# Reordering the output stage of a gated cross-attention kernel, and twelve matmuls on a zeroed tile ahead of its first product

## The chip, the cores and the metric

The kernel runs on all 8 cores of one Trainium2 chip. Every core computes 2 of the 16 batch entries with the same program and no exchange between the cores. The metric is the device time in microseconds of the slowest core; lower is better.

## The reference

Per batch entry there are 256 rows of `x` (1024 wide) and 256 rows of context (512 wide). All inputs are float32.

```python
memory_proj    = einsum('bme,de->bmd', memory, W_mem)                 # 256 x 1024
scores         = einsum('bnd,bmd->bnm', x, memory_proj) / sqrt(1024)
attn           = softmax(scores, axis=-1)
memory_context = einsum('bnm,bmd->bnd', attn, memory_proj)            # 256 x 1024
gate  = sigmoid(concat([x, memory_context]) @ W_gate.T + b_gate)      # W_gate 1024 x 2048
fused = x + gate * memory_context
out   = fused * rsqrt(mean(fused**2, axis=-1) + 1e-6) * norm_w
```

## The kernel before, in words

Every float32 operand of a matmul is cut in two: a high part, rounded by ScalarE (`copy`, line 286, or for the first slice by VectorE, line 481), and a low part, the difference, made by VectorE (`low`, line 476). A product is then three matmuls (`three`, high x high, high x low, low x high), all through `mm`, line 713. TensorE's program is, in this order: the projection of the context (four slices of 24 matmuls, accumulated in all 8 PSUM banks, the first slice split in two halves so that it can begin early), transposes, scores, softmax, attention times projection, and the gate.

The gate's matrix product is done by a scheme of seven block products in place of eight (`PRODUCTS`: M1, M7, M2, M6, M4, M5, M3, in TensorE's order). Its blocks are X0, X1 (x of the two entries), Y0, Y1 (the context result), their sums S1 to S4, the weight blocks B11, B21, B22 and their sums T1 to T4. The results leave in nine units (`UNITS`, 0 to 8): units 0 to 5 come from M2, M4 and M5 and additions on VectorE, unit 6 from M3's first product, units 7 and 8 from its second, done in two quarter-wide groups of 24 matmuls with 256 columns.

The order of the work on each engine is written out by hand, with semaphores between the engines. The output stage of one unit runs over three engines. ScalarE makes the sigmoid (`sigmoid`, line 424), VectorE multiplies with the context result (`gate_mem`, line 613) and adds x (`add_x`, line 619), ScalarE squares and sums along the row (`square`, line 429; for the last unit VectorE does it, line 704), POOL adds the sums of a row's units (`mean`, line 274) and, when a row block is complete, raises to the power -1/2 (line 278; line 269 for the last). Then the row block is scaled and multiplied with `norm_w`: in one instruction on VectorE (`scale`, line 624), or, for the first halves of row blocks 0 and 1, with the weighting first on VectorE (`weigh`, line 628) and the scaling on ScalarE (lines 462 and 468). Output transfers are issued by SP (lines 237 to 244) and ScalarE (line 471). G11, P21, P22 and P12 are the tiles that hold the gate of a unit; `row` holds the row blocks.

At the start VectorE sets the tile `ones`, from which POOL builds the identity matrix that the transposes use (`const_done`). SP and ScalarE issue the loads; the first product waits for the high parts of the first slices (`ct_high`, `wt0_high`).

Of the kernel before, what the change touches and what calls it, by code (L numbers as in the profile page):

```python
# [5 lines left out]
F32 = mybir.dt.float32  # L6
# [6 lines left out]
PART = 128  # L13
# [12 lines left out]
SCALE = 1.0 / float(D) ** 0.5  # L26
CHUNK = 2


def build(nc, xt, x, ct, wt, g1, g2, b_gate, norm_w, out):  # L30
# [12 lines left out]
    with ExitStack() as ctx:  # L43
        def sem(name):
            return ctx.enter_context(nc.semaphore(name))
# [4 lines left out]
        def at(name, shape, dtype, kb):  # L50
            return nc.alloc_sbuf_tensor_at(name, shape, dtype, offset=base + int(kb * KB))
# [33 lines left out]
        norm = at("norm", [PART, D], F32, 200)  # L85
        bias = at("bias", [PART, D], F32, 200)
        ident = at("ident", [PART, PART], F32, 204)
        ones = at("ones", [PART, PART], F32, 204.5)
# [49 lines left out]
        HALF = [slice(BANK * h, BANK * h + BANK) for h in range(2)]  # L138
        FOURTH = [slice(256 * c, 256 * c + 256) for c in range(4)]
        MPT_BANK = [[0, 1, 2, 3], [1, 2, 3, 7]]  # L140
# [13 lines left out]
        bias_in, norm_in = sem("bias_in"), sem("norm_in")  # L154
        ones_done, const_done = sem("ones_done"), sem("const_done")
        ct_high, ct_low, wt0_high, wt_high, wt_low = (sem("ct_high"), sem("ct_low"), sem("wt0_high"), sem("wt_high"),
# [30 lines left out]
        def _(sp):  # L187
# [53 lines left out]
            sp.dma_start(out[:, 0, HALF[0]], row[0][:, HALF[0]]).then_inc(out_done, DMA)  # L241
            for c in range(2, 4):
                sp.wait_ge(scaled, 2 + c)
                sp.dma_start(out[:, 1, FOURTH[c]], row[1][:, FOURTH[c]]).then_inc(out_done, DMA)
            sp.wait_ge(out_done, 8 * DMA)

# [37 lines left out]
        def _(act):  # L284
# [137 lines left out]
            def sigmoid(u, src):  # L422
                _, _, g = of_unit(u)
                nc.scalar.activation(g, src, ACT.Sigmoid).then_inc(sig_done, 1)

            def square(u):
                n, cols, g = of_unit(u)
                act.wait_ge(added, u + 1)
                nc.scalar.activation(g, row[n][:, cols], ACT.Square, scale=SCALE,  # L429
                                     accum_out=part[:, u:u + 1]).then_inc(sq_done, 1)  # L430
# [6 lines left out]
            for q in range(2):  # L437
                act.wait_ge(t1_in[q], DMA)
                high_b("T1", q)
            square(0)  # L440
            square(1)
            for q in range(2):
                act.wait_ge(b22_in[q], DMA)
                high_b("B22", q)
            for i in range(2):
                act.wait_ge(product_mm, product_done("M4", i))
                sigmoid(2 + i, bank(V_BANK[i]))
                square(2 + i)
            for i in range(2):
                act.wait_ge(u4_taken, 2 * i + 1)  # L450
                sigmoid(4 + i, P22[:, i, :])
                square(4 + i)

            act.wait_ge(product_mm, product_done("M3", 0))
            sigmoid(6, bank(C12_BANK[0]))
            act.wait_ge(product_mm, product_done("M3", 1))
            sigmoid(7, psum[:, C12_BANK[1], 0:256])
            square(6)
            square(7)
            act.wait_ge(weighted, 2)  # L460
            act.wait_ge(rstd_done, 3)
            nc.scalar.activation(row[0][:, HALF[0]], row[0][:, HALF[0]], ACT.Copy, scale=rstd[:, 0:1]
                                 ).then_inc(act_scaled, 1)
            act.wait_ge(product_mm, product_done("M3", 2))
            sigmoid(8, psum[:, C12_BANK[2], 0:256])
            act.wait_ge(rstd_done, NT)
            for c in range(2):
                nc.scalar.activation(row[1][:, FOURTH[c]], row[1][:, FOURTH[c]], ACT.Copy, scale=rstd[:, 1:2]
                                     ).then_inc(act_scaled, 1)
                act.wait_ge(act_scaled, 2 + c)  # L470
                act.dma_start(out[:, 1, FOURTH[c]], row[1][:, FOURTH[c]]).then_inc(out_done, DMA)

        @block.vector
        def _(dve):
            def low(dst, src, high):
                return nc.vector.tensor_tensor(dst, src, high.bitcast(F32), ALU.subtract)  # L476

            nc.vector.memset(ones[:, :], 1.0).then_inc(ones_done, 1)
            for h in range(2):
# [198 lines left out]
            dve.wait_ge(norm_in, DMA)  # L678
            dve.wait_ge(sq_done, 2)
            for n in range(2):  # L680
                weigh(n, HALF[0])
            gate_mem(4)
            add_x(4)
            for c in range(2):
                dve.wait_ge(product_mm, product_done("M5", 1 + c))
                nc.vector.tensor_tensor(P22[:, 1, QUARTER[c]], psum[:, C12_BANK[1 + c], 0:256], P22[:, 1, QUARTER[c]],
                                        ALU.add).then_inc(u4_taken, 1)
            scale(2, 1, slice(0, D))
            gate_mem(5)
            add_x(5)  # L690
            scale(3, 2, slice(0, D))
            gate_mem(6)
            add_x(6)
            gate_mem(7)
            add_x(7)
# [10 lines left out]
            dve.wait_ge(last_done, 1)  # L706
            for c in range(2, 4):
                scale(1, NT, FOURTH[c])

        @block.tensor  # L710
        def _(pe):
# [8 lines left out]
            def tile_of(n):  # L720
                return slice(PART * n, PART * n + PART)

            pe.wait_ge(ct_high, 1)
            for h in range(2):
# [180 lines left out]
```

## Time and profile before

| | |
|---|---|
| median of 3 runs | 150.01 us (149.76 to 150.65) |
| span of the profiled execution, slowest core (core 1) | 148.0 us |
| spans of the 8 cores | 145.9 to 148.0 us |
| TensorE, ScalarE, VectorE, POOL busy | 89%, 61%, 79%, 7% of the span |
| TensorE matmuls | 696 |
| chain that ended last | VectorE 35%, TensorE 30%, ScalarE 15%, issue 12%, DMA 4% |

The time of the runs is that of the device, the span goes from the first to the last instruction of the profiled execution; no device time of that one execution is listed apart. Spans and times in rows are microseconds from the start of the span, and in rows of the timeline the two first numbers are start and duration. PE is TensorE, DVE is VectorE, ACT is ScalarE; a q behind an engine's name is its sequencer.

### The profile page before, as it was taken

To read this page: it belongs to the slowest core of one execution; us is meant where nothing else is said; L and a number is where in the kernel's file an instruction comes from. 1 tells how busy PE (TensorE), PEld (TensorE's weight loads), DVE (VectorE), ACT (ScalarE), POOL (GpSimd) and SP (SyncE) were. 2 spreads that over 40 slices of the span, in tenths; PEclk is the share of its full clock that TensorE was granted. 3 is DMA by queue.
4 is the path that set the end of the run, shared out by engine and by line. 5 is a ranking of instruction groups with operands and counts; after the bars stand their busy time and mean duration, and the time that the engine had idled before them with its cause. 6 is when DMAs were issued, how large, how long until landed. Compare 5 with 4: busy or idle time off the path is not lost.

```text
span 148.0 us, 1768 instructions; the slowest of 8 cores (145.9 to 148.0 us)
## 1 busy us (share of the span) xinstructions
PE 131.3 (89%) x696; PEld 113.3 (77%) x696; DVE 116.4 (79%) x111; ACT 89.9 (61%) x108; POOL 9.7 (7%) x23
## 2 busy tenths in 40 slices
PE   0099999999999999999999999999999999999500
PEld 0078888898999899888888888888888889889400
DVE  0174864539996897699999999999999988775852
ACT  3143745379956682899797529999750771534332
POOL 1000000000500000000000001200000500122120
PEclk9999999999999999999999999999999999999965
DMA  4899999999999989400008193499999920003334
GB/s 65 226 328 267 330 336 315 331 336 182 281 286 241 221 184 299 173 4 4 0 0 283 46 374 146 71 235 243 271 346 283 309 92 0 0 0 142 142 142 142
DMA packets 6487, 28.41 MB, mean 192 GB/s; under 512 B 720, under 2 KB 1232, under 8 KB 4432
## 3 DMA queue, kind: packets, MB, share of 16 engines
q1 hardware_dynamic: 5472, 23.60, 49.7%
q0 software_dynamic: 576, 4.19, 14.1%
q10 hardware_dynamic: 432, 0.52, 1.7%
q8 instruction: 5, 0.08, 0.2%
q14 instruction: 2, 0.02, 0.0%
HBM read 26.21 MB, written 2.10 MB: 191 GB/s over the span
## 4 chain that ended last, share of the span: by engine, by line
DVE 35%; PE 30%; ACT 15%; issue 12%; DMA 4%; POOL 2%; POOLq 0%; ACTq 0%; DVEq 0%
PE psum L713 28%; DVE T_l L476 9%; DVE T_raw L535 5%; DMA wt_raw<-in_wt 4%; DVE B_l L476 4%; DVE row L619 3%; ACT P L429 2%; ACT T_h L286 2%; PE psum L764 2%; DVE P L613 2%; ACT T_raw L306 2%; DVE mp_l L476 2%; DVE S_raw L600 2%; DVE Y_l L476 1%; DVE S_l L476 1%
## 5 line engine op out<-in xcount | busy, mean ns | idle before, releaser
L713 PE MATMUL psum<-T_h,S_h 128*128 128x512 f32 (+1 forms) x56 | 20.2, 360 | 0.0
L713 PE MATMUL psum<-T_h,S_l 128*128 128x512 f32 (+1 forms) x56 | 20.1, 359 | 0.0
L713 PE MATMUL psum<-T_l,S_h 128*128 128x512 f32 (+1 forms) x56 | 20.1, 359 | 0.0
L713 PE MATMUL psum<-wt_h,ct_h 128*128 128x512 f32 x32 | 13.1, 453 | 7.6 <-DVE wt_h L481 7.6
L476 DVE TENSOR_TENSOR T_l<-T_raw,T_h 128x2048 fp32r<-128x2048 f32 x8 | 18.1, 2288 | 0.9 <-ACT T_h L286 0.8
L476 DVE TENSOR_TENSOR B_l<-B_raw,B_h 128x2048 fp32r<-128x2048 f32 x6 | 13.6, 2290 | 4.2 <-ACT B_h L286 4.2
L286 ACT ACTIVATE T_h<-T_raw 128x2048 fp32r<-128x2048 f32 x8 | 15.3, 1920 | 1.3 <-DMA T_raw<-in_g 1.3
L713 PEld LDWEIGHTS psum<-wt_h,ct_h 128*128 128x128 f32 x32 | 7.0, 222 | 9.0 <-ACT ct_h L286 7.5
L286 ACT ACTIVATE B_h<-B_raw 128x2048 fp32r<-128x2048 f32 x6 | 11.3, 1927 | 2.1 <-DMA B_raw<-in_g 2.1
L713 PEld LDWEIGHTS psum<-T_l,S_h 128*128 128x128 f32 x56 | 10.6, 189 | 1.6
L713 PEld LDWEIGHTS psum<-T_h,S_h 128*128 128x128 f32 x56 | 10.6, 189 | 1.6
L713 PEld LDWEIGHTS psum<-T_h,S_l 128*128 128x128 f32 x56 | 10.6, 189 | 1.6
L713 PE MATMUL psum<-wt_h,ct_l 128*128 128x512 f32 x32 | 11.7, 402 | 0.0
L429 ACT ACTIVATE P<-row 128x512 f32<-128x512 f32 (+1 forms) x6 | 3.6, 598 | 13.1 <-DVE row L619 13.0
L713 PE MATMUL psum<-wt_l,ct_h 128*128 128x512 f32 x32 | 11.3, 389 | 0.0
L286 ACT ACTIVATE S_h<-S_raw 128x2048 fp32r<-128x2048 f32 x4 | 7.6, 1920 | 3.5 <-DVE S_raw L600 3.5
L476 DVE TENSOR_TENSOR S_l<-S_raw,S_h 128x2048 fp32r<-128x2048 f32 x4 | 9.2, 2289 | 0.0
L713 PE MATMUL psum<-mpt_h,X_h 128*128 128x256 f32 x32 | 9.1, 285 | 0.0
L713 PE MATMUL psum<-mpt_l,X_h 128*128 128x256 f32 x32 | 9.0, 283 | 0.0
L713 PE MATMUL psum<-mpt_h,X_l 128*128 128x256 f32 x32 | 9.0, 283 | 0.0
L713 PE MATMUL psum<-B_l,S_h 128*128 128x256 f32 (+1 forms) x24 | 7.7, 319 | 0.0
L713 PE MATMUL psum<-B_h,S_h 128*128 128x256 f32 (+1 forms) x24 | 7.6, 319 | 0.0
(112 smaller groups left out, 326.7 us busy)
## 6 DMA issues: line engine op xcount, KB each, us to landing
B_raw<-in_g SPq DMA_DIRECT2D x6, 1024.0 KB, 15.7
T_raw<-in_g SPq DMA_DIRECT2D x6, 1024.0 KB, 14.2
T_raw<-in_g POOLq DMA_DIRECT2D x4, 1024.0 KB, 12.9
X_raw<-in_xt SPq DMA_DIRECT2D x4, 512.0 KB, 16.1
row<-in_x SPq DMA_DIRECT2D x4, 512.0 KB, 13.0
wt_raw<-in_wt SPq DMA_DIRECT2D x3, 512.0 KB, 11.1
ct_raw<-in_ct SPq DMA_DIRECT2D x4, 256.0 KB, 7.8
S_raw<-in_xt SPq DMA_DIRECT2D x2, 512.0 KB, 4.3
```

Of the source, the lines that this page charges most:

```text
L286: return nc.scalar.activation(dst, src, ACT.Copy)
L306: nc.scalar.activation(block[q][:, :, :], block[q][:, :, :], ACT.Copy, scale=-1.0).then_inc(signal, 1)
L429: nc.scalar.activation(g, row[n][:, cols], ACT.Square, scale=SCALE, accum_out=part[:, u:u + 1]).then_inc(sq_done, 1)
L476: return nc.vector.tensor_tensor(dst, src, high.bitcast(F32), ALU.subtract)
L535: nc.vector.tensor_tensor(out[:, :, :], left[:, :, :], right[:, :, :], op).then_inc(summed, 1)
L600: nc.vector.tensor_tensor(a_raw["S2"][:, four, :], a_raw["Y1"][:, four, :], a_raw["S3"][:, four, :], ALU.subtract).then_inc(summed, 1)
L613: nc.vector.tensor_tensor(g, g, mem[:, n, cols], ALU.mult).then_inc(gm_done, 1)
L619: nc.vector.tensor_tensor(row[n][:, cols], g, row[n][:, cols], ALU.add).then_inc(added, 1)
L713: return nc.tensor.matmul(tile, a, m, start=start, stop=stop, skip_group_check=True)
L764: last = nc.tensor.transpose(psum[:, bk, N * kk + PART * i:N * kk + PART * i + PART], src[:, 2 * b + i, tile_of(CHUNK * j + kk)], ident[:, :])
```

## The change

Two parts. First, a tile `zeros` (128 x 512) is set to zero as VectorE's first instruction, and TensorE does 12 matmuls on it into PSUM bank 7 ahead of the first product. Second, the hand-written orders of the output stage are changed on ScalarE and VectorE: the squares of units 0 and 1 move behind the roundings of B22 and the sigmoids of units 2 and 3; the squares of units 2 to 5 move behind the next sigmoid or two; on VectorE the weighting of row block 1 and the scales of row blocks 2 and 3 come later; and the last row block is scaled and stored in halves of 512 columns, one by each engine, in place of four quarters.

```diff
@@ -25,6 +25,7 @@
 NB, MB = N // PART, M // PART
 SCALE = 1.0 / float(D) ** 0.5
 CHUNK = 2
+WARM = 12
 
 
 def build(nc, xt, x, ct, wt, g1, g2, b_gate, norm_w, out):
@@ -84,6 +85,7 @@
 
         norm = at("norm", [PART, D], F32, 200)
         bias = at("bias", [PART, D], F32, 200)
+        zeros = at("zeros", [PART, BANK], F32R, 196)
         ident = at("ident", [PART, PART], F32, 204)
         ones = at("ones", [PART, PART], F32, 204.5)
         stat = at("stat", [PART, 64], F32, 205)
@@ -136,7 +138,6 @@
-        FOURTH = [slice(256 * c, 256 * c + 256) for c in range(4)]
@@ -152,7 +153,7 @@
         t3_in, t1_in = [sem(f"t3_{q}_in") for q in range(2)], [sem(f"t1_{q}_in") for q in range(2)]
         row_in = [sem(f"row{n}_in") for n in range(NT)]
         bias_in, norm_in = sem("bias_in"), sem("norm_in")
-        ones_done, const_done = sem("ones_done"), sem("const_done")
+        ones_done, const_done, zeros_done = sem("ones_done"), sem("const_done"), sem("zeros_done")
         ct_high, ct_low, wt0_high, wt_high, wt_low = (sem("ct_high"), sem("ct_low"), sem("wt0_high"), sem("wt_high"),
                                                       sem("wt_low"))
         x_high, x_low, b11_high, b11_low = sem("x_high"), sem("x_low"), sem("b11_high"), sem("b11_low")
@@ -239,10 +240,9 @@
             sp.dma_start(out[:, 0, HALF[1]], row[0][:, HALF[1]]).then_inc(out_done, DMA)
             sp.wait_ge(act_scaled, 1)
             sp.dma_start(out[:, 0, HALF[0]], row[0][:, HALF[0]]).then_inc(out_done, DMA)
-            for c in range(2, 4):
-                sp.wait_ge(scaled, 2 + c)
-                sp.dma_start(out[:, 1, FOURTH[c]], row[1][:, FOURTH[c]]).then_inc(out_done, DMA)
-            sp.wait_ge(out_done, 8 * DMA)
+            sp.wait_ge(scaled, 4)
+            sp.dma_start(out[:, 1, HALF[1]], row[1][:, HALF[1]]).then_inc(out_done, DMA)
+            sp.wait_ge(out_done, 6 * DMA)
 
         @block.gpsimd
         def _(pool):
@@ -437,44 +437,50 @@
             for q in range(2):
                 act.wait_ge(t1_in[q], DMA)
                 high_b("T1", q)
-            square(0)
-            square(1)
             for q in range(2):
                 act.wait_ge(b22_in[q], DMA)
                 high_b("B22", q)
             for i in range(2):
                 act.wait_ge(product_mm, product_done("M4", i))
                 sigmoid(2 + i, bank(V_BANK[i]))
-                square(2 + i)
-            for i in range(2):
-                act.wait_ge(u4_taken, 2 * i + 1)
-                sigmoid(4 + i, P22[:, i, :])
-                square(4 + i)
+            square(0)
+            square(1)
+            act.wait_ge(u4_taken, 1)
+            sigmoid(4, P22[:, 0, :])
+            square(2)
+            square(3)
+            act.wait_ge(u4_taken, 3)
+            sigmoid(5, P22[:, 1, :])
+            square(4)
+            square(5)
 
             act.wait_ge(product_mm, product_done("M3", 0))
             sigmoid(6, bank(C12_BANK[0]))
+            square(6)
             act.wait_ge(product_mm, product_done("M3", 1))
             sigmoid(7, psum[:, C12_BANK[1], 0:256])
-            square(6)
             square(7)
-            act.wait_ge(weighted, 2)
-            act.wait_ge(rstd_done, 3)
-            nc.scalar.activation(row[0][:, HALF[0]], row[0][:, HALF[0]], ACT.Copy, scale=rstd[:, 0:1]
-                                 ).then_inc(act_scaled, 1)
+
+            def scale_weighted(n, done):
+
+                act.wait_ge(weighted, n + 1)
+                act.wait_ge(rstd_done, done)
+                nc.scalar.activation(row[n][:, HALF[0]], row[n][:, HALF[0]], ACT.Copy, scale=rstd[:, n:n + 1]
+                                     ).then_inc(act_scaled, 1)
+
+            scale_weighted(0, 3)
             act.wait_ge(product_mm, product_done("M3", 2))
             sigmoid(8, psum[:, C12_BANK[2], 0:256])
-            act.wait_ge(rstd_done, NT)
-            for c in range(2):
-                nc.scalar.activation(row[1][:, FOURTH[c]], row[1][:, FOURTH[c]], ACT.Copy, scale=rstd[:, 1:2]
-                                     ).then_inc(act_scaled, 1)
-                act.wait_ge(act_scaled, 2 + c)
-                act.dma_start(out[:, 1, FOURTH[c]], row[1][:, FOURTH[c]]).then_inc(out_done, DMA)
+            scale_weighted(1, NT)
+            act.wait_ge(act_scaled, 2)
+            act.dma_start(out[:, 1, HALF[0]], row[1][:, HALF[0]]).then_inc(out_done, DMA)
 
         @block.vector
         def _(dve):
             def low(dst, src, high):
                 return nc.vector.tensor_tensor(dst, src, high.bitcast(F32), ALU.subtract)
 
+            nc.vector.memset(zeros[:, :].bitcast(F32), 0.0).then_inc(zeros_done, 1)
             nc.vector.memset(ones[:, :], 1.0).then_inc(ones_done, 1)
             for h in range(2):
                 dve.wait_ge(wt0_in[h], DMA)
@@ -676,21 +682,22 @@
             gate_mem(3)
             add_x(3)
             dve.wait_ge(norm_in, DMA)
-            dve.wait_ge(sq_done, 2)
-            for n in range(2):
-                weigh(n, HALF[0])
-            gate_mem(4)
-            add_x(4)
+            dve.wait_ge(sq_done, 1)
+            weigh(0, HALF[0])
             for c in range(2):
                 dve.wait_ge(product_mm, product_done("M5", 1 + c))
                 nc.vector.tensor_tensor(P22[:, 1, QUARTER[c]], psum[:, C12_BANK[1 + c], 0:256], P22[:, 1, QUARTER[c]],
                                         ALU.add).then_inc(u4_taken, 1)
-            scale(2, 1, slice(0, D))
+            gate_mem(4)
+            add_x(4)
             gate_mem(5)
             add_x(5)
-            scale(3, 2, slice(0, D))
+            dve.wait_ge(sq_done, 2)
+            weigh(1, HALF[0])
+            scale(2, 1, slice(0, D))
             gate_mem(6)
             add_x(6)
+            scale(3, 2, slice(0, D))
             gate_mem(7)
             add_x(7)
 
@@ -704,8 +711,7 @@
             nc.vector.tensor_tensor_reduce(g, row[1][:, cols], row[1][:, cols], 1.0 / float(D), guarded[:, 1:2],
                                            ALU.mult, ALU.add, part[:, LAST:LAST + 1]).then_inc(last_done, 1)
             dve.wait_ge(last_done, 1)
-            for c in range(2, 4):
-                scale(1, NT, FOURTH[c])
+            scale(1, NT, HALF[1])
 
         @block.tensor
         def _(pe):
@@ -720,6 +726,9 @@
             def tile_of(n):
                 return slice(PART * n, PART * n + PART)
 
+            pe.wait_ge(zeros_done, 1)
+            for _ in range(WARM):
+                mm(bank(7), zeros[:, 0:PART], zeros[:, :], start=True, stop=True)
             pe.wait_ge(ct_high, 1)
             for h in range(2):
                 pe.wait_ge(wt0_high, h + 1)
```

How the orders stand against each other. TensorE at the start of the program, before and then changed (`wt` and `ct` are the weight and the context, `_h` and `_l` high and low part):

```order
L713 MATMUL psum<-wt_h,ct_h 128x512 x8
L713 MATMUL psum<-wt_h,ct_l 128x512 x8
L713 MATMUL psum<-wt_l,ct_h 128x512 x8
L713 MATMUL psum<-wt_h,ct_h 128x512
L713 MATMUL psum<-wt_l,ct_h 128x512
```

```order
L719 MATMUL psum<-zeros 128x512 x12
L719 MATMUL psum<-wt_h,ct_h 128x512 x8
L719 MATMUL psum<-wt_h,ct_l 128x512 x8
L719 MATMUL psum<-wt_l,ct_h 128x512 x8
L719 MATMUL psum<-wt_h,ct_h 128x512
```

Twelve matmuls stand ahead of the first block of 24; nothing else of TensorE's order is moved.

VectorE from the end of unit 4 to the end of the program, before and then changed (`P_137` is P22, `P_135` is P12, `row_130` to `row_133` are row blocks 0 to 3, `stat` holds the reciprocal root, and the line numbers are shifted by 6 in the changed file):

```order
L686 TENSOR_TENSOR P_137<-psum,P_137 128x256 x2
L624 SCALAR_TENSOR_TENSOR row_132<-row_132,stat,norm 128x1024
L613 TENSOR_TENSOR P_137<-P_137,mem 128x512
L619 TENSOR_TENSOR row_133<-P_137,row_133 128x512
L624 SCALAR_TENSOR_TENSOR row_133<-row_133,stat,norm 128x1024
L613 TENSOR_TENSOR P_135<-P_135,mem 128x512
L619 TENSOR_TENSOR row_130<-P_135,row_130 128x512
L613 TENSOR_TENSOR P_135<-P_135,mem 128x256
L619 TENSOR_TENSOR row_131<-P_135,row_131 128x256
L624 SCALAR_TENSOR_TENSOR row_130<-row_130,stat,norm 128x512
```

```order
L619 TENSOR_TENSOR P_137<-P_137,mem 128x512
L625 TENSOR_TENSOR row_133<-P_137,row_133 128x512
L634 TENSOR_TENSOR row_131<-row_131,norm 128x512
L630 SCALAR_TENSOR_TENSOR row_132<-row_132,stat,norm 128x1024
L619 TENSOR_TENSOR P_135<-P_135,mem 128x512
L625 TENSOR_TENSOR row_130<-P_135,row_130 128x512
L630 SCALAR_TENSOR_TENSOR row_133<-row_133,stat,norm 128x1024
L619 TENSOR_TENSOR P_135<-P_135,mem 128x256
L625 TENSOR_TENSOR row_131<-P_135,row_131 128x256
L630 SCALAR_TENSOR_TENSOR row_130<-row_130,stat,norm 128x512
```

Each of the scales of row blocks 2 and 3, which need `stat`, has one more gate product and addition between itself and the sum it depends on.

ScalarE from the roundings of T1 to the first sum of row block 0's second unit, before and then changed (`G_134` is G11, `P_136` is P21; line 424 is the sigmoid, line 429 the square, line 286 a rounding):

```order
L286 ACTIVATE T_1_h<-T_1_raw 128x2048
L429 ACTIVATE G_134,stat<-row_130 128x512
L429 ACTIVATE G_134,stat<-row_131 128x512
L286 ACTIVATE B_0_h<-B_0_raw 128x2048
L286 ACTIVATE B_1_h<-B_1_raw 128x2048
L424 ACTIVATE P_136<-psum 128x512
L429 ACTIVATE P_136,stat<-row_132 128x512
L424 ACTIVATE P_136<-psum 128x512
L429 ACTIVATE P_136,stat<-row_133 128x512
L424 ACTIVATE P_137<-P_137 128x512
```

```order
L286 ACTIVATE T_1_h<-T_1_raw 128x2048
L286 ACTIVATE B_0_h<-B_0_raw 128x2048
L286 ACTIVATE B_1_h<-B_1_raw 128x2048
L424 ACTIVATE P_136<-psum 128x512 x2
L429 ACTIVATE G_134,stat<-row_130 128x512
L429 ACTIVATE G_134,stat<-row_131 128x512
L424 ACTIVATE P_137<-P_137 128x512
L429 ACTIVATE P_136,stat<-row_132 128x512
L429 ACTIVATE P_136,stat<-row_133 128x512
L424 ACTIVATE P_137<-P_137 128x512
```

The two roundings of B22 and both sigmoids of the V banks now stand ahead of the first two squares, and a sigmoid no longer waits behind the square of the unit before it.

## Rows read from the trace of the kernel before

**Rows 1.** The cores: span and mean granted TensorE clock of the slowest and the fastest.

```profile
core 1: 148.0 us, clock 0.978
...
core 6: 145.9 us, clock 0.978
```

**Rows 2.** Stage, core 1: busy PE, PEld, DVE, ACT, POOL; clock, DMA share, GB/s.

```profile
60.00:110.00 50.00, 50.00 (x241) 41.84 (x240) 48.76 (x35) 41.48 (x43) 1.72 (x2) 1.00 0.50 150
```

**Rows 3.** Waits of TensorE on core 1: total us, times, longest.

```profile
PE psum L713 <- DVE wt_h L481: 7.6, 1, 7.6
```

**Rows 4.** Timeline of TensorE, core 1, its last two matmuls (start, duration, us).

```profile
138.44 0.28 PE L713 MATMUL psum<-B_l,S_h 128*128 128x256 f32 x1
138.56 0.28 PE L713 MATMUL psum<-B_h,S_l 128*128 128x256 f32 x1
```

**Rows 5.** Timeline of TensorE, core 1, the first product.

```profile
7.55 3.75 PE L713 MATMUL psum<-wt_h,ct_h 128*128 128x512 f32 x8 [7.55 <-DVE wt_h L481]
11.10 2.33 PE L713 MATMUL psum<-wt_h,ct_l 128*128 128x512 f32 x8
...
15.09 0.39 PE L713 MATMUL psum<-wt_h,ct_h 128*128 128x512 f32 x1
...
31.18 0.39 PE L713 MATMUL psum<-wt_h,ct_l 128*128 128x512 f32 x1
```

**Rows 6.** Waits of VectorE on core 1: total us, times, longest.

```profile
DVE row L624 <- POOL stat L278: 3.6, 3, 1.7
```

**Rows 7.** Timeline of ScalarE, core 1, end of the program.

```profile
141.08 0.72 ACT L462 ACTIVATE row<-row,stat 128x512 f32<-128x512 f32 x1 [0.41 <-POOL stat L278]
141.71 0.37 ACT L424 ACTIVATE P<-psum 128x256 f32<-128x256 f32 x1
...
145.14 0.51 ACT L468 ACTIVATE row<-row,stat 128x256 f32<-128x256 f32 x1 [0.44 <-ACT row L468]
```

**Rows 8.** Timeline of VectorE, core 1, start of the program.

```profile
0.89 0.17 DVE L478 MEMSET ones<- 128x128 f32 x1 [0.89 <-PEq L898]
...
8.58 1.22 DVE L476 TENSOR_TENSOR wt_l<-wt_raw,wt_h 128x1024 fp32r<-128x1024 f32 x1
...
11.28 1.23 DVE L476 TENSOR_TENSOR wt_l<-wt_raw,wt_h 128x1024 fp32r<-128x1024 f32 x1 [0.88 <-ACT wt_h L286]
...
31.61 0.69 DVE L557 COPY mp_raw<-psum 128x512 f32<-128x512 f32 x1 [0.67 <-PE psum L713]
```

**Rows 9.** Timeline of TensorE, core 6, the first product.

```profile
5.09 3.75 PE L713 MATMUL psum<-wt_h,ct_h 128*128 128x512 f32 x8 [5.09 <-ACT ct_h L286]
...
12.81 0.39 PE L713 MATMUL psum<-wt_h,ct_h 128*128 128x512 f32 x1
```

**Rows 10.** Timeline of VectorE, unit 0's gate product: core 6, then core 1.

```profile
111.23 0.69 DVE L613 TENSOR_TENSOR G<-G,mem 128x512 f32<-128x512 f32 x1
...
113.52 0.69 DVE L613 TENSOR_TENSOR G<-G,mem 128x512 f32<-128x512 f32 x1
```

**Rows 11.** One source line, core 1: the two loads of B22.

```profile
L226 SPq DMA_DIRECT2D B_raw<-in_g x2: 477/497/517, 96.7 to 97.2; - x2
...
DMA to landing us min/median/max: 16.2/17.2/18.3
```

**Rows 12.** Timeline of VectorE, core 1, output stage.

```profile
123.28 0.69 DVE L673 TENSOR_TENSOR P<-psum,P 128x512 f32<-128x512 f32 x1
...
141.02 0.75 DVE L624 SCALAR_TENSOR_TENSOR row<-row,stat,norm 128x512 f32<-128x512 f32 x1 [0.89 <-POOL stat L278]
142.11 0.43 DVE L613 TENSOR_TENSOR P<-P,mem 128x256 f32<-128x256 f32 x1 [0.34 <-ACT P L424]
...
144.25 0.88 DVE L624 SCALAR_TENSOR_TENSOR row<-row,stat,norm 128x256 f32<-128x256 f32 x2 [0.73 <-POOL stat L269]
```

**Rows 13.** DMA issues, core 1, two short windows: KB each, median us to landing.

```profile
out<-row SPq DMA_DIRECT2D x1, 256.0 KB, 2.7
...
out<-row ACTq DMA_DIRECT2D x1, 128.0 KB, 2.0
```

## The prediction

> **What bounds the kernel now.** I read the cores first. Core 1 is the slowest, core 6 the fastest, 2.1 us apart [rows 1]. The executions shown have a median of 150.01 us (149.76 to 150.65), and the profiled span is 148.0 us; its own device time is not shown apart, so I count 2.0 us around the span and make the sum on core 1's clock, where the last record ends at 148.04 us. Then the busy time by stage: TensorE is busy for all 50 of the 50 us between 60 and 110 us [rows 2], and in the list of waits it has one single wait, 7.6 us before its first matmul [rows 3]. So TensorE is the bound from its first matmul to its last, which starts at 138.56 us [rows 4]. Two stretches are left where time can be won: what lies before full speed, and the 9.5 us behind the last matmul.
>
> The front: on core 1 eight matmuls take 11.10 - 7.55 = 3.55 us, 0.444 us each, while the 71 intervals from 15.09 to 31.18 us take 16.09 us, 0.227 us each [rows 5]. Same shapes, no wait listed, half the rate: that is the lower of the two clock levels (1.2 GHz against 2.4), although the granted clock is written as 1.00 over that stretch too. The spacing decides here, not that column.
>
> The end: behind the last matmul the order of ScalarE and VectorE is the bound. VectorE waited 3.6 us in three places for the reciprocal root that POOL makes from ScalarE's sum of squares [rows 6]. The last sigmoid starts at 141.71 us [rows 7], 2.8 us after its product could be read.
>
> **The change, part by part.** *The zeroed tile and 12 matmuls.* VectorE's first instruction becomes a memset four times as large as the 0.17 us one at 0.89 us [rows 8]; at most 4 x 0.17 = 0.68 us. The old one follows later by that much; its readers are the identity matrix on POOL, needed by the transposes at 31.4 us, and nothing else. VectorE had nothing to do until the weights land. So the 12 matmuls start near 0.89 + 0.68 = 1.6 us, and even at 0.444 us each end by 1.6 + 5.3 = 6.9 us. They write PSUM bank 7, which the first product overwrites. TensorE was idle until 7.55 us on core 1: nothing is delayed there, with 0.6 us to spare. On core 6 the data come sooner and the first product started at 5.09 us [rows 9]: it is pushed to 6.9 us at worst, and its 24 matmuls at 0.227 us end at 12.3 us, still ahead of the 12.81 us at which the next block of 24 began there. So an early core loses nothing.
>
> *What full speed brings.* On core 1 the first block of 24 matmuls lasts 15.09 - 7.55 = 7.54 us; at 0.227 us it is 5.44 us. The next block could start at 12.99 us. It needs the low part of the second weight slice, ready at 11.28 + 1.23 = 12.51 us: in time by 0.5 us. Inside the first block the latest part, the low half of the first weight slice, is ready at 8.58 + 1.22 = 9.80 us [rows 8], and its 17th matmul asks for it at 7.55 + 16 x 0.227 = 11.18 us. **Front term: -2.1 us** at the start of that block. The lower bound is 0 (zeros do not raise the clock, or it falls again in the 0.6 us and more of idle time behind them); the upper is this 2.1. I take the upper, since the first product itself raised the clock within 24 matmuls on both cores and 12 slow ones last nearly as long as all the slow ones of core 1. The Trainium skill ("TensorE: Matmul & The Clock Gate", Part 1) says that the ramp penalty is under 1% of a typical kernel span. By that the term would be under 1.5 us and the time 145.7 us or more; the spacing on core 1 shows 2.1 us, 1.4%, and the measurement decides.
>
> *Does it reach the end?* TensorE's whole work behind it is gapless, so it moves as one piece if the others keep up. VectorE is busy for 48.76 of 50 us between 60 and 110 us [rows 2], which looks like a second bound. Core 6 is the test: it began the second block 15.09 - 12.81 = 2.28 us ahead of core 1, and the same VectorE instruction late in the program starts at 111.23 us there against 113.52 us, 2.29 us ahead [rows 5, 9, 10]. VectorE follows at full distance. After the change core 1 stands where core 6 stood before, and no core has to go where none was seen.
>
> *The order of the end.* ScalarE now does both B22 roundings before the first squares, both sigmoids of the V banks together, then squares as their sums come; VectorE moves one weighting, the second scale and the third back behind work that needs no reciprocal. The B22 halves landed 16 to 18 us after their issues at 96.7 and 97.2 us [rows 11], so by 115.5 us: ScalarE now waits for that with sigmoids 2 and 3 and squares 0 and 1 queued behind, done near 120 us, and VectorE reads the first of them no sooner than 123.28 us [rows 12]. The cover is 3 us; a B22 transfer later than that would push VectorE's whole tail by the excess.
>
> VectorE's work from 123.28 us to the end of row 0's scale (141.02 + 0.75) is 18.5 us, of which at least 3.6 us were waits [rows 6, 12]: at most 14.9 us of work, done by 138.2 us. VectorE therefore waits for TensorE from here on, not for POOL. TensorE's last three groups end, counted back from 138.56 us at 0.12 us a quarter-wide matmul [rows 4]: 24 of them are 2.88 us, so the group before the last starts its last matmul at 135.68 us. A reader starts 0.04 us after the modelled end (copy at 31.61 us against 31.18 + 0.39) [rows 5, 8]. Unit 7 then: sigmoid 136.00, gate product 136.4, sum 136.9, row 0's scale to 138.1 us; ScalarE: squares to 137.9, row 0's other half 0.72 us [rows 7] to 138.6 us. Both are free before the last product is readable at 138.56 + 0.28 + 0.04 = 138.88 us, ScalarE with only 0.3 us to spare.
>
> From there, by the distances in [rows 7, 12]: last sigmoid 138.88 (was 141.71); gate product +0.40, 139.28; the last scale 144.25 - 142.11 = 2.14 us later, 141.42. It is now one half of 0.75 us on VectorE and one of 0.72 us on ScalarE, in place of two quarters each: done at 142.17 us, where the second ScalarE quarter was done at 145.14 + 0.51 = 145.65 us. This is 3.5 us earlier. The last transfers are 256 KB each in place of 128 KB: 2.7 us to land (with another beside it) against 2.0 us [rows 13]. They land at 142.19 + 2.7 = 144.9, and the span ends 0.4 us behind, 145.3 us. **Tail term: -2.8 us.** Bounds: -3.5 us if the halves land as fast as the quarters; -2.0 us if they take 0.5 us more side by side and ScalarE's 0.3 us is missed.
>
> Sum on the profiled execution: 148.0 - 2.1 - 2.8 = 143.1 us of span; with 2.0 us around it **145.1 us**, 3.3% under the median.
>
> **The rivals.**
> - *No warm clock at the data.* The 12 matmuls pass but the first product still runs at 0.444 us. For: no row shows a zeroed operand or a pause after so short a run. Against: core 1's own ramp. Only the tail is won: 147.2 us. Chance 0.14.
> - *The front is given back.* VectorE's share of 48.76 in 50 us, or a transfer that no TensorE signal starts, holds the middle. Against: core 6. Up to 2.1 us back: 146 to 147.2 us. Chance 0.08.
> - *The tail keeps a wait.* ScalarE is late for the last sigmoid because row 0's copy or a square lies ahead of it, or the two large transfers collide: half of the tail term, 146.5 us. Chance 0.08.
> - *The granted clock falls in the dense stretch*, the one on the other side. All eight cores now begin dense matmuls at the same moment, 1.6 us, where cores 6 and 1 began at 5.09 and 7.55 us. Between 13 us and 136.4 us TensorE is the bound, 123 us, so each 1% of clock lost costs 1.2 us; 4.9 us of gain are gone at 4%, beyond it the kernel is slower; 8% gives 155 us. Against it: the stretch of 50 us has a granted clock of 1.00 [rows 2] with all cores at work. Chance 0.06, half of it within 0.5% of no change. The Trainium skill (same page, the warning on the peak-current limiter) tells of 13/16 of the clock once three cores of a die run dense matmuls, which zeroed operands alone do not trip. By that the 123 us would be 28 us longer. The row with 1.00 contradicts it for this kernel; its chance is inside the 0.06.
>
> **How the numbers follow.** Forecast 0.64, rivals 0.14, 0.08, 0.08, 0.06. The time is the likeliest case's, 145.1 us. Its own range is 144.4 (halves land fast) to 146.0 us (tail bound of -2.0). The range reaches past the first rival: 144.2 to 147.4 us, leaving out the clock case and the outer ends. About 0.5% (0.75 us) is what a measurement can tell from no change. Faster 0.94: the first four cases all are; same 0.03, slower 0.03: the halves of the last.
>
> **What would show it.** Right: on the slowest core the first block's matmuls are 0.227 us apart from the first on, the second block starts near 13.0 us, the last matmul starts near 136.4 us, the only TensorE wait is in front of the data; the last sigmoid follows the last matmul at once, VectorE's waits for the reciprocal shrink to one short one, and 6.7 us lie between the last matmul's start and the end of the span (9.5 before). Wrong: 0.44 us spacing behind 7 us, a listed TensorE wait after 13 us, a last sigmoid over 0.5 us behind the last matmul, or a granted clock under 1.00 in the middle.

## The result, and the profile after

The changed kernel took 145.59 to 145.82 us in the executions that the comparison uses, against 149.76 to 150.65 us before: ratio 0.969, 95% interval 0.966 to 0.972, 3.1% faster. The median over all six of its executions is 146.95 us, because two took 164 us with a granted clock of 0.82 on the four cores of one die and one took 148.09 us, and the ratio leaves those three out. A second take on another occasion gave 0.970 (0.968 to 0.973). Forecast were 145.1 us, 3.3%.

The profiled execution took 145.82 us with a span of 144.1 us on its slowest core, now core 7. The cores, slowest and fastest, against [rows 1]:

```profile
core 2: 141.8 us, clock 0.986
...
core 7: 144.1 us, clock 0.986
```

TensorE's waits on core 7, against the single one of [rows 3] (total us, times, longest):

```profile
PE psum L719 <- DVE zeros L483: 1.5, 1, 1.5
PE psum L719 <- ACT ct_h L286: 1.1, 1, 1.1
```

The first wait is for the zeroed tile, the second for the data; no other is listed. The timeline of TensorE at the start, core 7 (start, duration), against [rows 5]:

```profile
1.51 5.49 PE L719 MATMUL psum<-zeros 128*128 128x512 f32 x12 [1.51 <-DVE zeros L483]
8.15 2.08 PE L719 MATMUL psum<-wt_h,ct_h 128*128 128x512 f32 x8 [1.15 <-ACT ct_h L286]
10.06 1.98 PE L719 MATMUL psum<-wt_h,ct_l 128*128 128x512 f32 x8
...
13.69 0.39 PE L719 MATMUL psum<-wt_h,ct_h 128*128 128x512 f32 x1
```

Eight matmuls of the first product take 10.06 - 8.15 = 1.91 us where they took 3.55 us: the upper clock level is there when the data are. It is there only just in time: the twelve matmuls on zeros take 5.49 us on this core, so they ran at the lower level to the last. The block of 24 takes 5.54 us where it took 7.54 us. The end of TensorE's work on core 7, against [rows 4]:

```profile
137.15 0.28 PE L719 MATMUL psum<-B_h,S_l 128*128 128x256 f32 x1
```

ScalarE behind it, core 7, against [rows 7]:

```profile
136.34 0.71 ACT L468 ACTIVATE row<-row,stat 128x512 f32<-128x512 f32 x1
137.47 0.38 ACT L424 ACTIVATE P<-psum 128x256 f32<-128x256 f32 x1 [0.41 <-PE psum L719]
140.02 0.72 ACT L468 ACTIVATE row<-row,stat 128x512 f32<-128x512 f32 x1 [2.17 <-POOL stat L269]
140.77 0.38 ACTq L476 DMA_DIRECT2D out<-row  x1
```

The last sigmoid now waits 0.41 us for TensorE and starts 0.32 us behind the start of the last matmul; before, it started 3.15 us behind it. VectorE, core 7, against [rows 12]:

```profile
130.39 1.28 DVE L630 SCALAR_TENSOR_TENSOR row<-row,stat,norm 128x1024 f32<-128x1024 f32 x1 [0.46 <-POOL stat L278]
132.35 0.69 DVE L619 TENSOR_TENSOR P<-P,mem 128x512 f32<-128x512 f32 x1 [0.67 <-ACT P L424]
133.07 0.69 DVE L625 TENSOR_TENSOR row<-P,row 128x512 f32<-128x512 f32 x1
133.69 1.28 DVE L630 SCALAR_TENSOR_TENSOR row<-row,stat,norm 128x1024 f32<-128x1024 f32 x1
...
137.88 0.42 DVE L619 TENSOR_TENSOR P<-P,mem 128x256 f32<-128x256 f32 x1 [1.26 <-ACT P L424]
```

Of the three waits for the reciprocal roots of row blocks 0, 2 and 3, 3.6 us together [rows 6], one of 0.46 us is left; the wait of 0.73 us for that of the last row block is as before. VectorE's waits are now for the sigmoids of units 6 and 8, and these follow TensorE at once. The last stores on core 7, a window around their issues (KB each, us to landing), against [rows 13]:

```profile
out<-row ACTq DMA_DIRECT2D x1, 256.0 KB, 2.7
out<-row SPq DMA_DIRECT2D x1, 256.0 KB, 2.9
```

The profile's shares of the chain that ended last say the same in one line:

```profile
PE 88%; DMA 5%; issue 2%; DVE 1%; ACT 1%; POOLq 0%; POOL 0%; DVEq 0%
```

Before, VectorE had 35% of that chain and TensorE 30%; now TensorE has 88% of it.

### The profile page after: what moved, and what is told of

Same layout as the page of the kernel before. It is cut to its first block, busy times and chain, and to the rows that moved or that the text cites. A ratio compares the mean times of both kernels' runs of the same rounds, so it can differ in the third digit from the quotient of the medians.

```text
span 144.1 us, 1790 instructions; the slowest of 8 cores (141.8 to 144.1 us)
## 1 busy us (share of the span) xinstructions
PE 134.8 (94%) x708; PEld 115.6 (80%) x708; DVE 116.6 (81%) x111; ACT 89.8 (62%) x107; POOL 13.3 (9%) x23
## 4 chain that ended last, share of the span: by engine, by line
PE 88%; DMA 5%; issue 2%; DVE 1%; ACT 1%; POOLq 0%; POOL 0%; DVEq 0%
PE psum L719 82%; PE psum L773 5%; DMA ct_raw<-in_ct 5%; PE psum L802 1%; DVE row L630 1%; ACT ct_h L286 0%; POOLq L44 0%; DVE P L619 0%; DVE row L625 0%; ACT P L424 0%; ACT P L429 0%; POOL stat L274 0%; DVEq L629 0%
## 5 line engine op out<-in xcount | busy, mean ns | idle before, releaser
L719 PE MATMUL psum<-wt_h,ct_h 128*128 128x512 f32 x32 | 11.4, 392 | 1.1 <-ACT ct_h L286 1.1
L719 PE MATMUL psum<-wt_h,ct_l 128*128 128x512 f32 x32 | 11.3, 389 | 0.0
L719 PE MATMUL psum<-wt_l,ct_h 128*128 128x512 f32 x32 | 11.3, 389 | 0.0
L274 POOL TENSOR_TENSOR stat<-stat 128x1 f32<-128x1 f32 x8 | 5.4, 679 | 32.7 <-ACT G L429 22.8
L719 PEld LDWEIGHTS psum<-wt_h,ct_h 128*128 128x128 f32 x32 | 5.9, 188 | 3.0 <-ACT ct_h L286 1.8
```

The costliest lines, as they stand in the source:

```text
L274: pool.tensor_tensor(guarded[:, one], part[:, u:u + 1], eps if u in BEGINS else guarded[:, one], ALU.add).then_inc(guarded_done, 1)
L719: return nc.tensor.matmul(tile, a, m, start=start, stop=stop, skip_group_check=True)
```

## The experiments

Unless said otherwise the distances are read on the slowest core of the profile. "Behind the last matmul" is from the start of TensorE's last matmul to the end of the span: 9.48 us before, 6.91 us changed.

**The 12 matmuls alone**, output stage as before, in two takes.

```diff
+            nc.vector.memset(zeros[:, :].bitcast(F32), 0.0).then_inc(zeros_done, 1)
...
+            pe.wait_ge(zeros_done, 1)
+            for _ in range(WARM):
+                mm(bank(7), zeros[:, 0:PART], zeros[:, :], start=True, stop=True)
```

> The kernel before with the 12 matmuls on zeros alone; the order of the output stage is the old one. My theory (front and tail add up): the last matmul of the slowest core starts at 136.4 to 137.2 us instead of 138.56 us, the 9.5 us behind it stay, so the time falls by 1.4 to 2.1 us, to 148.3 to 149.0 us, a ratio near 0.988. Rival, the front is given back in the middle or by the output stage: under 0.5 us of gain, ratio above 0.997. Rival, zeros do not raise the clock at the data: spacing of 0.43 us in the first product, no gain.

Measured: 163.96 us in the median, ratio 1.09; in each of the seven executions four cores or more were at a granted clock of 0.82. This says nothing of the front. The granted clock of the profile, in tenths of full speed in 40 slices:

```profile
PEclk9998888888888888888888888888888888888886
```

> The kernel before with the 12 matmuls alone, once more, because the granted clock of the first take was 0.82 on all or most cores from about 12 us on, so that its time says nothing of the front. Where the granted clock stays at 1.00, my theory asks for 148.3 to 149.0 us and 9.5 us behind the last matmul; the rival that the front is given back for 150 us.

Again 163.5 us in the median, with cores at 0.82. One of six executions had all cores above 0.96 and took 149.68 us, outside the 148.3 to 149.0 us expected; its slowest core has a mean of 0.966 and 147.9 us, its other seven cores 0.976 and more and 146.4 us at most. The profile has six cores near full clock. The slowest of them, by its row among the cores, its second block's first matmul and its last matmul:

```profile
core 4: 146.6 us, clock 0.977
```

```profile
13.55 0.39 PE L716 MATMUL psum<-wt_h,ct_h 128*128 128x512 f32 x1
...
137.02 0.28 PE L716 MATMUL psum<-B_h,S_l 128*128 128x256 f32 x1
```

The block begins 1.54 us before that of the slowest core of the kernel before (15.09) and the last matmul starts 1.54 us sooner (138.56): nothing is given back in the 123 us between. 9.56 us lie behind it, the old tail. With 1.8 to 2 us around the span that is 148.4 to 148.6 us, inside the expectation, but this is an estimate from the span of one core and no timed execution shows it. The cores at 0.82 come in neighbouring pairs; in this profile cores 2 and 3 are one, beside full clock on cores 0 and 1:

```profile
core 1: 146.2 us, clock 0.979
core 2: 161.6 us, clock 0.817
```

**The new orders alone**, without tile and matmuls (the `diff` above taken out of the changed kernel).

> The changed kernel without the zeroed tile and the 12 matmuls. My theory: the last matmul starts at 138 to 138.6 us on the slowest core as before, 6.9 us lie behind it in place of 9.5, time 2.6 us under the kernel before, 147.8 us, ratio near 0.983. Together with the kernel that has the 12 matmuls alone it adds up to the whole change (0.969) within 0.3 us. Rival, the tail's gain needs the earlier TensorE: under 1.5 us.

Measured: 147.74 to 148.41 us, ratio 0.986 (0.982 to 0.990). The slowest core of the profile, its span and its last matmul:

```profile
core 2: 146.3 us, clock 0.989
```

```profile
139.31 0.28 PE L716 MATMUL psum<-B_h,S_l 128*128 128x256 f32 x1
```

7.0 us lie behind the last matmul, as expected, so the orders need no earlier TensorE. The last matmul itself starts 0.75 us later than in the kernel before, because the data came at 7.65 us and 13 matmuls ran slowly on that core. This makes the time gain 2.1 us and not 2.6. The times do not add up within the 0.3 us expected: the two parts give 1.5 us and 2.1 us, 3.6 us against 4.6 us together, and 4.1 us with the 2.6 us that the tail alone would give. By stages they do add up: the last matmul comes 1.5 us sooner with the one part, and 2.5 us less lie behind it with the other, 4.0 us; the profile of the changed kernel shows 1.41 + 2.57 us. The rest would be when the data came in the executions that were timed; this was not separated.

**Fewer and more matmuls on zeros**: `WARM` 6, 9 and 24.

> The changed kernel with 6 matmuls on zeros in place of 12; they end near 4.4 us. Theory, the clock rises because TensorE is at work without a long pause until the data come: with a pause from 4.4 to 7.5 us on the late cores the first product there runs at 0.43 us again, and the time is that of the new orders alone, 147.5 to 148 us. Rival, any matmuls in the first microseconds are enough: spacing 0.227 us and 145.7 us as with 12.

Measured with 6: 147.3 to 148.1 us, ratio 0.985 (0.982 to 0.987), the time of the new orders alone. TensorE on the slowest core (core 4):

```profile
1.51 2.93 PE L719 MATMUL psum<-zeros 128*128 128x512 f32 x6 [1.51 <-DVE zeros L483]
7.38 3.75 PE L719 MATMUL psum<-wt_h,ct_h 128*128 128x512 f32 x8 [2.94 <-DVE wt_h L487]
```

Behind a pause of 2.9 us the first product runs at 0.44 us again. On the core that sets the time six bring nothing. On core 0, with a pause of 1.5 us, only three matmuls of the first product ran slowly, so the six count for something there. The number and the pause changed together in this experiment; it does not tell which of the two decides.

> The changed kernel with 9 matmuls on zeros; at 0.43 us they end near 5.9 us. On the cores whose data come near 5 us the first product follows at once and the second block starts no later than with 12 (by 13 us). On the cores whose data come near 7.5 us the pause is 1.6 us and more. Theory: a pause of that length costs the clock of part of the cores, and the slowest second block starts between the 13.7 us of 12 matmuls and the 15.7 us of 6; time 145.7 to 147.5 us. Rival: 9 do as well as 12, 13.7 us and 145.7 us.

Measured with 9: 145.46 to 147.06 us, ratio 0.9725 (0.969 to 0.976). The profile is of an execution of 148.52 us, which the ratio leaves out. Two of its cores show the two cases. Core 3, whose data came early:

```profile
5.12 1.98 PE L719 MATMUL psum<-wt_h,ct_h 128*128 128x512 f32 x8
```

Core 2, whose data came 2.1 us after the zeros: its timeline, and its stage from 8.0 to 11.3 us (columns as in [rows 2]):

```profile
1.51 3.74 PE L719 MATMUL psum<-zeros 128*128 128x512 f32 x9 [1.51 <-DVE zeros L483]
7.33 3.20 PE L719 MATMUL psum<-wt_h,ct_h 128*128 128x512 f32 x8 [2.08 <-DVE wt_h L487]
```

```profile
8.00:11.30 3.30, 3.30 (x10) 2.56 (x9) 2.91 (x4) 2.32 (x3) 0.00 (x0) 0.50 1.00 329
```

The clock had risen, since the last of the nine and the first of the product ran fast, and fell to 0.50 within 0.7 us of the product's start. Ten matmuls took 3.3 us. Core 4 (pause of 1.96 us) and core 7 (2.36 us) show the same. On core 1 the product ran at the low level from its start, and its second block began at 16.35 us, outside the 13.7 to 15.7 us expected, because the data came at 8.4 us:

```profile
8.41 3.75 PE L719 MATMUL psum<-wt_h,ct_h 128*128 128x512 f32 x8 [2.69 <-DVE wt_h L487]
```

On the four cores with early data, and a pause under 0.1 us, the clock did not fall again behind the same nine matmuls. So the bound that the first rival of the prediction names (the clock falls again in the idle time) is real: behind nine it fell after pauses of 1.96 to 2.36 us. Behind twelve it stayed at 1.15 us (core 7 of the changed kernel) and also on a core of its second take that had to wait longer:

```profile
8.26 1.85 PE L719 MATMUL psum<-wt_h,ct_h 128*128 128x512 f32 x7 [1.50 <-DVE wt_h L487]
```

The longest pause behind twelve in any profile is 1.72 us (core 4 of the first take with quarters), and the clock stayed up there too.

> The changed kernel with 24 matmuls on zeros. About 10 slow ones and 14 at 0.227 us end at 1.5 + 4.5 + 3.2 = 9.2 us, behind the data of every core, so the first product starts at 9.2 us on all cores and its second block at 14.6 us. The slowest core of the changed kernel began that block at 13.7 us: 0.9 us later, 146.6 us. Rival, the matmuls on zeros are hidden anyway (the second weight slice is the bound of the front): 145.7 us as with 12.

Measured with 24: 147.56 to 148.47 us, ratio 0.987 (0.983 to 0.991), slower than the 146.6 us forecast by 1.0 to 1.9 us. The slowest core (core 2):

```profile
1.51 8.59 PE L719 MATMUL psum<-zeros 128*128 128x512 f32 x24 [1.51 <-DVE zeros L483]
9.93 1.98 PE L719 MATMUL psum<-wt_h,ct_h 128*128 128x512 f32 x8
...
15.37 0.39 PE L719 MATMUL psum<-wt_h,ct_h 128*128 128x512 f32 x1
```

The zeros are not hidden: every one behind the arrival of the data delays the second block. I had counted 10 slow ones, the eight cores show 7 to 14, and the slowest core is the one with 14; hence 9.93 and not 9.2 us. That is 0.7 us of the miss. In the profiled execution of 148.46 us another 0.3 us lie behind the last matmul (7.18 us) and 0.7 us around the span (2.4 us against 1.8).

**The order of VectorE as before**, ScalarE's new one kept.

```diff
-            dve.wait_ge(sq_done, 1)
-            weigh(0, HALF[0])
+            dve.wait_ge(sq_done, 2)
+            for n in range(2):
+                weigh(n, HALF[0])
+            gate_mem(4)
+            add_x(4)
...
-            gate_mem(4)
-            add_x(4)
+            scale(2, 1, slice(0, D))
             gate_mem(5)
             add_x(5)
-            dve.wait_ge(sq_done, 2)
-            weigh(1, HALF[0])
-            scale(2, 1, slice(0, D))
+            scale(3, 2, slice(0, D))
             gate_mem(6)
             add_x(6)
-            scale(3, 2, slice(0, D))
```

> The changed kernel with VectorE's order of the output stage as before (both weightings together, scales of row blocks 2 and 3 ahead of the gate products of units 5 and 6); ScalarE's new order stays. Theory, VectorE's order carries the tail: it waits for the reciprocal again, row 0's scale ends near 141 us on the old clock and the last sigmoid is queued behind it on ScalarE; 2.0 to 2.4 us of the tail's gain are lost, time near 147.9 us. Rival, ScalarE's order carries it: under 0.5 us lost.

The one execution in which no core was near 0.82 took 148.14 us (147.9 expected); in its profile 9.50 us lie behind the last matmul of its slowest core (core 1): the whole gain of the tail, 2.6 us, is lost, somewhat more than the 2.0 to 2.4 us expected. VectorE there:

```profile
129.87 1.29 DVE L630 SCALAR_TENSOR_TENSOR row<-row,stat,norm 128x1024 f32<-128x1024 f32 x1 [2.22 <-POOL stat L278]
...
134.18 1.28 DVE L630 SCALAR_TENSOR_TENSOR row<-row,stat,norm 128x1024 f32<-128x1024 f32 x1 [1.69 <-POOL stat L278]
```

Both long waits for the reciprocal are back, 3.9 us, and the last sigmoid starts 2.90 us behind the start of the last matmul.

**The order of ScalarE as before**, VectorE's new one kept (`square` right behind its `sigmoid`, the first two squares ahead of the B22 roundings, `square(6)` behind `sigmoid(7)`).

> The changed kernel with ScalarE's order as before (each square right behind its sigmoid, B22 after the first squares); VectorE's new order stays. Theory: sigmoids 3 and 5 come 1.3 us late and cost VectorE two waits, but these end before unit 6's product is readable, so TensorE still sets the end: under 0.3 us lost, time near 145.8 us. Rival, ScalarE's order carries the tail: 2 us lost.

One execution without cores at 0.82, 146.33 us (145.8 expected); the profile has two cores near full clock, with 7.57 and 7.63 us behind the last matmul: 0.7 us lost, over twice the bound that I gave. VectorE and then ScalarE on core 0, where the last matmul starts at 136.40 us:

```profile
129.84 0.69 DVE L616 TENSOR_TENSOR P<-P,mem 128x512 f32<-128x512 f32 x1 [1.31 <-ACT P L424]
```

```profile
136.41 0.42 ACT L429 ACTIVATE P<-row 128x256 f32<-128x256 f32 x1 [1.27 <-DVE row L622]
...
136.83 0.70 ACT L465 ACTIVATE row<-row,stat 128x512 f32<-128x512 f32 x1
137.44 0.36 ACT L424 ACTIVATE P<-psum 128x256 f32<-128x256 f32 x1
```

The late sigmoid of unit 5 costs VectorE 1.31 us, and from there VectorE has no idle time up to 137.1 us: the wait does not end in the shadow of unit 6, contrary to what I had argued. So the square and row 0's copy come late on ScalarE and the last sigmoid stands behind them, at +1.04 us instead of +0.32 us. The two orders depend on each other: ScalarE's alone gives nothing (9.50 us behind the last matmul against 9.48 us), VectorE's alone 1.9 us, both 2.6 us; the halves of the last row block are in all three.

**The last row block in quarters**, as before, in the changed kernel.

```diff
-            scale_weighted(1, NT)
-            act.wait_ge(act_scaled, 2)
-            act.dma_start(out[:, 1, HALF[0]], row[1][:, HALF[0]]).then_inc(out_done, DMA)
+            act.wait_ge(weighted, 2)
+            act.wait_ge(rstd_done, NT)
+            for c in range(2):
+                nc.scalar.activation(row[1][:, FOURTH[c]], row[1][:, FOURTH[c]], ACT.Copy, scale=rstd[:, 1:2]
+                                     ).then_inc(act_scaled, 1)
+                act.wait_ge(act_scaled, 2 + c)
+                act.dma_start(out[:, 1, FOURTH[c]], row[1][:, FOURTH[c]]).then_inc(out_done, DMA)
...
-            scale(1, NT, HALF[1])
+            for c in range(2, 4):
+                scale(1, NT, FOURTH[c])
```

SP's stores of the second half change in the same way.

> The changed kernel with the last row block scaled and stored in four quarters as before. In the changed kernel 4.87 us lay between the start of the last reduction and the last landing, in the kernel before 4.62 us, so the halves should have cost, not gained: theory 0.2 to 0.3 us less than the changed kernel behind the last matmul (6.7 us in place of 6.9). Rival, as in the prediction's sum, the halves finish the arithmetic 0.5 us sooner and win: 7.2 us behind the last matmul.

> The changed kernel itself once more, beside the two below on one chip. Theory: a ratio of 0.969 to 0.972 to the kernel before, 6.9 us behind the last matmul on cores with a granted clock near 1.

> The changed kernel with the last row block in four quarters, once more. Its first take showed 6.67 to 6.82 us behind the last matmul on the cores whose granted clock stayed near 1, against 6.90 to 7.21 us in the changed kernel. Theory: the same distances again, and 0.2 us less time than the changed kernel, so a version ahead of both. Rival: the distances overlap and the times differ by less than 0.1 us.

In the first take every execution had cores at 0.82 (ratio 1.089, not a measure of the edit); four cores of its profile were near full clock, with 6.67 to 6.82 us behind the last matmul. In the second take the profile has all eight, 6.69 to 6.83 us, against 6.92 to 7.23 us on the eight cores of the changed kernel beside it (7.01 us on the slowest and ratio 0.970; expected were 6.9 us and 0.969 to 0.972): the distances do not overlap. The slowest core of the second take (core 3), its last matmul, its last ScalarE work and its stores:

```profile
136.83 0.28 PE L726 MATMUL psum<-B_h,S_l 128*128 128x256 f32 x1
```

```profile
140.64 0.51 ACT L479 ACTIVATE row<-row,stat 128x256 f32<-128x256 f32 x1 [0.44 <-ACT row L479]
141.18 0.34 ACTq L482 DMA_DIRECT2D out<-row  x1
```

```profile
out<-row SPq DMA_DIRECT2D x2, 128.0 KB, 2.1
out<-row ACTq DMA_DIRECT2D x2, 128.0 KB, 2.2
```

The last store is issued 0.7 us later behind the last matmul than in the changed kernel (4.35 against 3.66 us), but the quarters need 1.9 to 2.3 us to land where the halves need 2.7 to 2.9, and the first ones are already under way. The single execution without cores at 0.82 took 145.29 us, against 146.03 and 146.45 us of the changed kernel on the same chip. In the two profiles 0.45 us of that is when the data came (7.81 against 8.26 us) and 0.3 us is the tail's. One timed execution does not show a time; the shorter tail is shown on eight cores against eight.

## Why the prediction was right, and where it was off

- **The zeroed tile.** Zeroing took 0.48 us, not up to 0.68, and the matmuls began at 1.51 us (1.6 forecast). They end by 7.0 us on core 7 (6.9). Core 2, with early data, began its second block at 11.37 us: early cores lose nothing, as argued.
- **The front term**, -2.1 us. The block shrank by 7.54 - 5.54 = 2.0 us, so the term held but for 0.1 us, lost in the product's first matmuls (1.91 us for eight, where 0.227 us each would be 1.82). But the slowest core got its data at 8.15 us where core 1 had them at 7.55, so the second block began at 13.69 us (forecast 12.99) and TensorE's last matmul at 137.15 us (forecast 136.4). Of the term 1.4 us reached the metric in this profile. The step that was mis-sized is the assumption that the slowest core's data come at one fixed time; over the profiles of this study they came at 7.4 to 8.4 us. That the clock was up at the data was in part luck: the forecast set 12 slow matmuls against those of core 1, which are 10. Core 7 ran all 12 slowly, and of the eight cores of the profile with 24 one ran 14 slowly. The Trainium skill ("TensorE: Matmul & The Clock Gate", Part 1) puts the ramp at under 1% of a typical kernel span, from which the estimate for this span is under 1.5 us. The block on one core shows 2.0 us, 1.35%, so here the measurement decides.
- **It reaches the end.** Right: from 15.09 to 13.69 and from 138.56 to 137.15 us, 1.40 and 1.41 us. VectorE at 49.56 of 50 us between 60 and 110 us on core 7 held nothing back. The forecast said that no core has to go where none was seen; core 2 did, with its second block 1.44 us and its last matmul 1.39 us ahead of those of core 6 before, and nothing held it back either.
- **The tail term**, -2.8 us: it was 2.57 us. Every step up to the stores held within 0.03 us, counted from the start of the last matmul: last sigmoid 0.32 (0.32 forecast), last scale 2.88 (2.86), last issue 3.66 (3.63). What was too small is the landing: 2.9 us and not 2.7 for the later store, so the end came at 6.91 and not 6.7 us. ScalarE's spare 0.3 us was 0.41 us.
- **The halves.** The sum counted the arithmetic 0.5 us sooner and the landing 0.7 us longer, and still kept halves inside a gain. The quarters show that this part of the change is a loss of 0.2 us: the new orders carry the tail term, in spite of the halves.
- **The two kernels' surroundings.** 1.8 us around the span and not 2.0. So 145.1 forecast and the 145.8 us of the profiled execution differ by +0.7 (front) + 0.2 (tail) - 0.2.
- **The rivals.** No warm clock at the data: in no profile with 12, but with 6 on both late cores (data behind 6 us); with 9 it was lost on all four, on three of them only behind the start of the product. In the execution of the changed kernel that took 148.09 us it probably came true: its slowest core has a mean clock of 0.975 where the other seven show 0.984 and more, and the three cores whose clock fell again behind 9 matmuls show 0.974 to 0.976. No trace shows it. The front given back: no. A tail that keeps a wait: not as the change stands, only with one of the two orders alone. The granted clock falling: not in the profiled execution, where it is 1.00 between 60 and 110 us. But it came, at 0.82 on two cores or more, in 6 of the 12 executions of the changed kernel, in 43 of the 53 of all kernels with 12 matmuls on zeros, in 3 of 6 with 24, in 3 of 6 with the new orders alone, in none of 11 with 6 or 9, and in none of the 39 of the kernel before, taken beside them. So it goes with these changes, though the matmuls on zeros are not needed for it, and its cause stays open. The chance of 0.06 was far too small. The 3.1% and the forecast hold for executions without it; with it the changed kernel takes 164 us, 14 us more than before.

## What to carry to other kernels

If an engine is the bound from its first to its last instruction, look for gain where it has not yet begun at full rate and behind its last result; the trace of a faster core shows whether the rest can follow. Work that only keeps TensorE busy pays if it reaches close to the data and does not run past them: here 12 with pauses of up to 1.7 us kept the clock, 9 with pauses of 2 us lost it again, 6 were too few and 24 too many. Look at the granted clock of every execution before you keep such a change: here half of them lost more to it than the others gained. In an output stage over several engines, put nothing that needs a reciprocal from another engine directly behind its cause, and change the orders of both engines together: ScalarE's order alone gave nothing, VectorE's alone three quarters of the gain.

## What the runs showed of the hardware

- The clock is lost after a short pause as well: after 9 matmuls on zeros and a pause of 2.1 us, the product started fast and the granted clock was 0.50 from 8.0 to 11.3 us. With 12 and a pause of 1.50 us it stayed. Zeroed operands raise the clock as the first product did: 7 to 14 slow matmuls over the eight cores of the profile with 24, 6 to 14 over those of the kernel before on its own operands.
- The granted clock also took a value between full and half: 0.82 as the mean of a core's span, in both cores of a neighbouring pair at once, beginning within 14 us of the start (the clock line of the first experiment). The Trainium skill ("TensorE: Matmul & The Clock Gate", Part 1, the warning on the peak-current limiter) tells of a whole die at 13/16, 0.8125, under dense work on three cores. The level agrees with these rows. The extent does not always, since the profile of the second take of the matmuls alone has cores 2 and 3 at 0.82 and cores 0 and 1 of the same die at 0.98. Nor does dense work on all cores of a die bring it every time: the kernel before has no core under 0.96 in any of the 33 executions for which the clock of each core is listed.
- Two stores of 256 KB side by side landed 2.7 and 2.9 us after their issue, four of 128 KB after 1.9 to 2.3 us.
